# Attention and expert block, 16 batches: query store in two parts, another PSUM bank for one transpose, half of a selection moved

### What does this kernel compute?

```python
# attention, H = 16 heads of 8, LEFT, RIGHT = 64, 8
q, k, v = proj(Wq, bq), proj(Wk, bk), proj(Wv, bv)        # of _layernorm(x)
attn = jnp.einsum('bhld,bhrd->bhlr', q, k) * scale
dist = jnp.clip(jnp.arange(L)[None, :] - jnp.arange(L)[:, None], -LEFT, RIGHT) + LEFT
rel = jnp.einsum('bhld,lrd->bhlr', q, dist_emb[dist]) * scale
attn = jax.nn.softmax(attn + rel, axis=-1)
x = x + einsum('bhlr,bhrd->bhld', attn, v)(...) @ Wo.T + bo
# experts, x = _layernorm(x), 8 of them, 64 wide
logits = x @ gate_w.T
sel, rw = jnp.argmax(logits, -1), jax.nn.sigmoid(jnp.max(logits, -1))
for e in range(8):
    xs = x * (rw * (sel == e))[:, None]
    out = out + (xs @ w_up[e].T) * jax.nn.silu(xs @ w_gate[e].T) @ w_down[e].T
```

### What does the change do?

SyncE's queue stores the queries of i2 in two halves, each as soon as its half of QP is written, and ahead of the store of a result (out<-Y) instead of behind it; those who wait for the store wait for both halves. The transpose of the second norm's rows goes to bank BA instead of BC and waits for the first half of the query copies only. The selection of i1's keys is split: the half in BC runs ahead of the expert numbers' product, the half in BA where both were; ScalarE copies them in that order.

```diff
--- before.py
+++ after.py
@@ -320,7 +320,7 @@
                     if (due := last.count(NCH, NCH)) is not None:
                         sp.wait_ge(s_sc_full, due)
                         apart(sp, nxt)
-                    sp.wait_ge(s_qpd[nxt.par], nxt.half(16, 16))
+                    sp.wait_ge(s_qpd[nxt.par], nxt.half(32, 32))
                     apart(sp, nxt)
                     for a in range(4):
                         sp.dma_start(R[nxt.par][32 * a:32 * a + 32, :, :, :, :].rearrange(
@@ -338,22 +338,22 @@
                     load_xf(nxt3)
                 if cur.there():
                     load_xb(cur)
+                nxt2 = Batch(trip, u + 2)
+                if nxt2.there():
+                    if (due := nxt2.by(-2).half(64, 64)) is not None:
+                        sp.wait_ge(s_r[nxt2.par], due)
+                    for half in range(2):
+                        sp.wait_ge(s_qp, nxt2.count(2, half + 1))
+                        x = slice(2 * L * half, 2 * L * half + 2 * L)
+                        sp.dma_start(turned_q[nxt2.par].rearrange("a p x -> p a x")[:, :, x],
+                                     QP[:, :, :].rearrange("p a x -> p (a x)")[:, 0:4 * NG * L].rearrange(
+                                         "p (a x) -> p a x", a=4)[:, :, x]).then_inc(s_qpd[nxt2.par], 16)
                 late = Batch(trip, u - 2)
                 if late.there():
                     sp.wait_ge(s_yf, late.count(1, 1))
                     apart(sp, late)
                     sp.dma_start(out[bass.ds(late.b, 1), :, :].rearrange("o (t p) d -> p (o t) d", p=P),
                                  Y[late.par][:, :, :]).then_inc(s_y[late.par], 16)
-                nxt2 = Batch(trip, u + 2)
-                if nxt2.there():
-                    if (due := nxt2.by(-2).half(64, 64)) is not None:
-                        sp.wait_ge(s_r[nxt2.par], due)
-                        apart(sp, nxt2)
-                    sp.wait_ge(s_qp, nxt2.count(2, 2))
-                    apart(sp, nxt2)
-                    sp.dma_start(turned_q[nxt2.par].rearrange("a p x -> p a x"),
-                                 QP[:, :, :].rearrange("p a x -> p (a x)")[:, 0:4 * NG * L].rearrange(
-                                     "p (a x) -> p a x", a=4)).then_inc(s_qpd[nxt2.par], 16)
 
             run(sp, step_all)
             for par in range(2):
@@ -440,16 +440,19 @@
                     pe.wait_ge(s_kf, due)
                 select(BB, 1, slice(2 * L, NQK), range(NG), s_self_full)
 
-            def keys(bt):
-                if not bt.there():
-                    return
-                warm_up("keys", bt)
-                pe.wait_ge(s_qk16, bt.count(2, 2))
-                pe.wait_ge(s_qd, bt.count(2, 2))
-                if (due := bt.by(-1).count(2, 1)) is not None:
-                    pe.wait_ge(s_m16, due)
-                select(BA, 1, slice(L, 2 * L), (0, 1), s_selk_full)
-                select(BC, 1, slice(L, 2 * L), (2, 3), s_selk_full)
+            def keys(bt, half):
+
+                if not bt.there():
+                    return
+                if half == 1:
+                    warm_up("keys", bt)
+                    pe.wait_ge(s_qk16, bt.count(2, 2))
+                    pe.wait_ge(s_qd, bt.count(2, 2))
+                    select(BC, 1, slice(L, 2 * L), (2, 3), s_selk_full)
+                else:
+                    if (due := bt.by(-1).count(2, 1)) is not None:
+                        pe.wait_ge(s_m16, due)
+                    select(BA, 1, slice(L, 2 * L), (0, 1), s_selk_full)
 
             def pv(bt, half):
 
@@ -551,11 +554,9 @@
                     return
                 warm_up("x2_turn", bt)
                 pe.wait_ge(s_x2n, bt.count(2, 2))
-                if (due := bt.by(3).count(2, 2)) is not None:
+                if (due := bt.by(3).count(2, 1)) is not None:
                     pe.wait_ge(s_qd, due)
-                if (due := bt.by(2).count(1, 1)) is not None:
-                    pe.wait_ge(s_v, due)
-                turn(BC, lambda s, t: X2N[:, s, t, :], s_x2t_full)
+                turn(BA, lambda s, t: X2N[:, s, t, :], s_x2t_full)
 
             def queries(bt, half):
                 if not bt.there():
@@ -568,8 +569,6 @@
                 else:
                     if (due := bt.by(-1).count(1, 1)) is not None:
                         pe.wait_ge(s_v, due)
-                    if (due := bt.by(-4).count(1, 1)) is not None:
-                        pe.wait_ge(s_x2t, due)
                     select(BC, 0, slice(0, L), (2, 3), s_selq_full)
 
             def logits(bt):
@@ -632,10 +631,11 @@
                 score_chunk(m1, 14)
                 max_chunk(i0, 15)
                 score_chunk(m1, 15)
+                keys(i1, 1)
                 experts(m2)
                 max_turn(i0)
                 pv(m1, 0)
-                keys(i1)
+                keys(i1, 0)
                 keys_far(i1)
                 pv(m1, 1)
                 values(i1)
@@ -703,8 +703,8 @@
                     return
                 if (due := bt.by(-2).count(NCH, NCH)) is not None:
                     act.wait_ge(s_sc_full, due)
-                for half, bank in enumerate((BA, BC)):
-                    act.wait_ge(s_selk_full, bt.count(2, half + 1))
+                for half, bank in ((1, BC), (0, BA)):
+                    act.wait_ge(s_selk_full, bt.count(2, 2 - half))
                     copy(K4[bt.par][:, 2 * half:2 * half + 2, :],
                          bank[:, :].rearrange("p (g l) -> p g l", g=2), ACT.Identity,
                          bias=KB[:, 0:1]).then_inc(s_k4, 1)
@@ -726,7 +726,7 @@
                         act.wait_ge(s_zero, 1)
                     if (due := bt.by(-1).half(64, 64)) is not None:
                         act.wait_ge(s_z[1 - bt.par], due)
-                    if (due := bt.by(-1).half(16, 16)) is not None:
+                    if (due := bt.by(-1).half(32, 32)) is not None:
                         act.wait_ge(s_qpd[1 - bt.par], due)
                 act.wait_ge(s_selq_full, bt.count(2, half + 1))
                 copy(QP[:, :, 2 * L * half:2 * L * half + 2 * L].rearrange("p a (x z) -> p a x z", z=4)[:, :, :, 0],
@@ -766,7 +766,7 @@
                 if (due := bt.by(-1).count(2, 2)) is not None:
                     act.wait_ge(s_xm, due)
                 act.wait_ge(s_x2t_full, bt.count(1, 1))
-                copy(X2T[:, :, :], turned(BC), ACT.Copy).then_inc(s_x2t, 1)
+                copy(X2T[:, :, :], turned(BA), ACT.Copy).then_inc(s_x2t, 1)
 
             def turned_h(bt):
                 if not bt.there():
```

### Where does the old version spend its time?

The page is one execution under the profiler, slowest core; times in us unless marked ns, Lnnn a source line. Parts: engine busy times, 40 slices in busy tenths (PEclk is TensorE's granted clock), DMA queues, the critical chain, the costliest instruction groups (busy, mean ns, idle before and its releaser), DMA issues.

```text
span 542.8 us, 19461 instructions
## 1 busy us (share of the span) xinstructions
PE 464.3 (86%) x8190; PEld 387.6 (71%) x8190; DVE 397.0 (73%) x1036; ACT 283.1 (52%) x530; POOL 149.9 (28%) x248
## 2 busy tenths in 40 slices
PE   5677987898897988888888989898988888888787
PEld 2345767788795978687787869696978787777545
DVE  6436547688777887878788878888887878795653
ACT  1324464657283755747483828384756657345210
POOL 3402202233242314142332424241314141213110
PEclk8778998899899899999999999999999999999999
DMA  6154352252506061423426260707061523300000
GB/s 173 58 127 131 68 147 51 101 97 94 115 31 177 2 178 31 144 64 106 103 92 118 74 134 12 197 2 196 14 181 28 158 42 123 75 17 8 11 11 11
DMA packets 38967, 47.51 MB, mean 88 GB/s; under 512 B 7392, under 2 KB 20064, under 8 KB 38880
## 3 DMA queue, kind: packets, MB, share of 16 engines
q1 hardware_dynamic: 35808, 42.07, 29.3%
q10 hardware_dynamic: 3072, 4.20, 3.2%
HBM read 23.05 MB, written 18.87 MB: 77 GB/s over the span
## 4 chain that ended last, share of the span: by engine, by line
PE 61%; DMA 12%; issue 9%; DVE 6%; ACT 4%; SPq 4%; POOL 2%; ACTq 1%; DVEq 0%; POOLq 0%
PE SC L388 9%; PE MX L388 9%; PE MX L395 6%; PE PO L467 6%; PE SC L395 6%; DMA Z<-M 6%; DMA turned_q<-QP 6%; PE MX L370 4%; PE BA L374 2%; PE BA L376 2%; PE BA L375 2%; SPq L326 2%; SPq L335 2%; PE BB L374 2%; PE BB L376 2%
## 5 line engine op out<-in xcount | busy, mean ns | idle before, releaser
L1037 DVE TRANSPOSE_TENSOR_REDUCE MXR<-MX 128x16 f32<-128x512 f32 x256 | 177.3, 708 | 73.1 <-PE MX L395 70.6
L697 ACT ACTIVATE PT<-SC 128x512 f32<-128x512 f32 x256 | 145.7, 597 | 80.6 <-PE SC L395 78.8
L388 PE MATMUL MX<-Z,K 128*128 128x128 f16 x832 | 81.7, 221 | 25.1 <-issue 22.7
L388 PE MATMUL SC<-Z,K 128*128 128x128 f16 x832 | 82.0, 222 | 7.8 <-DMA Z<-M 4.5
L388 PEld LDWEIGHTS MX<-Z,K 128*128 128x128 f16 x832 | 54.4, 99 | 30.7 <-issue 24.8
L395 PE MATMUL SC<-R,TZ 128*128 128x64 f16 x1408 | 71.5, 193 | 0.0
L395 PE MATMUL MX<-R,TZ 128*128 128x64 f16 x1408 | 71.2, 193 | 0.0
L467 PE MATMUL PO<-PT,VS 128*32 128x256 f32 x1024 | 61.9, 382 | 2.6 <-DVE OT L987 2.2
L395 PEld LDWEIGHTS SC<-R,TZ 128*128 128x128 f16 x1408 | 59.6, 98 | 0.0
L395 PEld LDWEIGHTS MX<-R,TZ 128*128 128x128 f16 x1408 | 59.3, 98 | 0.0
L388 PEld LDWEIGHTS SC<-Z,K 128*128 128x128 f16 x832 | 51.2, 98 | 10.7 <-DMA Z<-M 6.0
(11 more groups left out here) (133 smaller groups left out, 1016.8 us busy)
## 6 DMA issues: line engine op xcount, KB each, us to landing
turned_q<-QP SPq DMA_DIRECT2D x16, 1024.0 KB, 6.0
R<-turned_q SPq DMA_DIRECT2D x64, 256.0 KB, 4.7
Z<-QD ACTq DMA_DIRECT2D x64, 64.0 KB, 2.4
XF<-in_x SPq DMA_DIRECT2D x16, 128.0 KB, 4.1
XB<-in_x SPq DMA_DIRECT2D x16, 128.0 KB, 3.7
out<-Y SPq DMA_DIRECT2D x16, 128.0 KB, 1.9
Z<-M SPq DMA_DIRECT2D x64, 2.0 KB, 4.8
WF<-in_w_all SPq DMA_DIRECT2D x1, 768.0 KB, 4.4
```

Of the source, the lines that this page charges most:

```text
L388: last = mm(bank[:, P * g:P * g + P], keys_of, Z[bt.par][:, :, g, QR * lb:QR * lb + QR], start=g == 0, stop=g == NG - 1 and not groups, sk ...
L697: copy(PT[bt.par][:, rt, :, QR * lb:QR * lb + QR], SC[n % 2][:, :].rearrange("p (h l) -> p h l", h=NH), ACT.Exp, scale=SCALE).then_inc(s_e ...
L1037: v.tensor_reduce(MXR[:, rt, :].rearrange("p (j g b) -> p g j b", j=4, b=8)[:, :, :, lb], MX[n % 2][:, :].rearrange("p (h l) -> p h l", l= ...
```

### How long did it take before?

| | us |
|---|---|
| median of three runs | 543.41 |
| profiled execution's own time | 544.58 |
| its span in the profile | 542.8 |
| TensorE matmuls busy | 464.3 (86%) |
| VectorE busy | 397.0 (73%) |
| ScalarE busy | 283.1 (52%) |
| GpSimd busy | 149.9 (28%) |

### Faster or slower?

New time over old: 0.957, so faster.

With the change the kernel takes 517.93 us (median, 516.16 to 519.20) against 542.87 us before, run beside it. The ratio is 0.957, with a 95% interval of 0.949 to 0.965: faster by 4.3%; the medians are 24.9 us apart. The ratios and intervals in this document leave out executions in a slower state of the chip, so they are not exactly the quotients of the medians. The profiled execution took 516.16 us, its span is 514.2 us; the span of the one before was 542.8 us. TensorE's matmuls are busy 458.2 us, or 89% of the span instead of 86%.

What follows compares the result with a forecast made beforehand. TensorE was taken to bound the steady steps apart from a few waits. A gain of 1.5 us in each of 15 steps, 22 us, from 543.4 us gave 521 us; predicted 522 us, range 510 to 536 us (8 in 10).

Steps and rivals of the forecast that it cites:

- The wait was for R: Before the first chunk of maxima, TensorE waits 1.46 us per step for R, whose load needs the landed store of QP.
- The distance by which R moves: R comes about 1.6 us earlier: store issued 0.3 us sooner, half landing 1.3 us sooner; the 1.46 us wait goes.
- the sum: Gain of 1.5 us in each of 15 steps, 22 us in all, taken from 543.4 us.
- The order of the stores: QP's store was issued behind the output's; issuing its second half ahead of it gains about 0.3 us.
- The transpose counted nothing: The transpose loses its 0.96 us wait, but the logits still wait for ScalarE's copy X2T; nothing counted.
- The early half of the keys: Fills the 0.45 us wait before the expert numbers, but TensorE reaches R's wait earlier; with earlier R at most 1.6 us.

### Why was the prediction right: the store's head start, with its size off?

**The main cause.** The time fell from 542.87 to 517.93 us because the relative term's queries reach TensorE sooner. They go from QP (the queries that ScalarE copied) to DRAM and back into R, and the first chunk of maxima of each batch waited for that R: 22.7 us in all in the trace of before. Now the first half is stored while ScalarE still copies the second. With this change of the store alone, and nothing else, the kernel took 517.79 us against 540.54 us, and the wait fell to 4.2 us. The change without its store took 534.28 us. So the store carries nearly all of the gain.

**The wait was for R.** The prediction read a wait for which the profile shows no releaser ("issue") as the wait for R, since R's load could start only when the store had landed. This held: the wait went with nothing but the store changed. SyncE's queue, which issues R's load, waited 74.8 us for the store in all in the trace of before and 42.4 us in that of the change.

**The distance by which R moves.** The prediction had R come 1.6 us earlier, 0.3 us of it by the order of the stores and 1.3 us because a half would land in 4.7 us instead of 6.0. This term was mis-sized: the halves landed in 3.0 to 3.3 us. From QP complete to the start of R's load it was 6.2 us on average before (12 steps of the trace, 5.2 to 7.0), 4.1 us with the whole change and 3.5 us with the store alone, so R moved by 2.1 and 2.7 us and not by 1.6. The time came out all the same, since a step can gain no more than the waits that hang on R. The prediction took the length of the half from a load of 128 KB (3.7 us). The store of 128 KB by the same queue stands in the profile of before too:

```profile
out<-Y SPq DMA_DIRECT2D x16, 128.0 KB, 1.9
```

A line between it and the store of 1024 KB (6.0 us) would have given an estimate of 3.7 us for the half, nearer to what was measured.

The Trainium skill, DMA: Bandwidth & Descriptors, section "Anatomy of one DMA — SWDGE (gpsimd) path", fits a DMA issued from GpSimd with about 2.0 us plus the bytes at 436 GB/s; an estimate by it is 3.2 us for 512 KB and 4.4 us for 1024 KB. The halves with a head start agree with it (3.0 to 3.3 us), although they are issued from SyncE, and two halves issued together do not (4.5 us). The whole store agrees in the kernel with only the order changed (median 4.4 us) and not in the one of before (6.0 us).

**A second wait that the sum left out.** Behind the load of R the same queue issues the write of the maxima into Z (Z<-M), for which the scores waited 3.5 us between 150 and 450 us in the trace of before. With the store alone it was 0.3 us. Together with the 14.6 us before the first chunk that is 1.8 us in each of 10 steps, and the steady step fell from about 29.0 to 27.1 us. The forecast 22 us were reached by the store alone (22.8 us).

**Fewer bytes per store are not why it lands sooner.** The prediction sized the gain by the bytes of one store and not by the time at which the first half leaves. With two halves that both start when the second is ready, the kernel took 544.18 us, slower than before, and R's load began 6.2 us after QP was complete. The only difference from the kernel that took 517.79 us is when the first half starts. The Trainium skill, DMA: Bandwidth & Descriptors, section "Bandwidth", has the rule to batch DMAs to 1 MiB or more; this pair agrees with it, as one store of 1024 KB in the same place took 536.09 us (on another chip, each compared with the kernel before beside it: 0.992 against 1.009). That rule is on bandwidth; here a half that left early was worth more.

**The order of the stores.** Forecast 0.3 us per step; with the order alone the kernel was 4.5 us faster, which is 0.3 us in each of 15 steps. The time agrees. In the trace R's load moved further, from 6.2 to 5.1 us after QP complete on average, because the store landed in 4.4 us instead of 6.0; that trace is of the fastest execution (531.07 us) and the one of before of a rather slow one (544.58 us), and no run told why the store landed sooner.

**The transpose counted nothing.** ScalarE's copy X2T was named as the later party. The transpose's wait of 13.8 us became one of 11.5 us before the logits. With the transpose put back and the rest of the change kept, the kernel took 514.30 us, so the transpose in BA gave nothing, and may cost some 3 us; that is not settled.

**The early half of the keys, and both small parts without the store.** The prediction held that without an earlier R they only bring TensorE to its wait sooner. This step missed: with the store as before, the early half of the keys and the moved transpose together took 534.28 us against 540.54 us, 0.5 to 1.4% faster, and the wait before the first chunk fell from 22.7 to 18.4 us instead of growing. It stays open which of the two parts does it, and whether they do it by way of the store, which landed in 4.9 us in that trace instead of 6.0. Beside the earlier store the early half of the keys seems to be worth 3.5 us (514.30 against 517.79 us, same chip, overlapping executions): the wait before the expert numbers fell from 6.1 to 0.7 us and the steady step from 27.1 to 26.83 us.

**The clock is not the main cause.** The trace of before has short stretches at the lower of the two levels of TensorE's clock (1.2 GHz): the granted clock is 0.50 from 102 to 104 us, after two us in which matmuls were busy for 1.06 us. The trace of the change has none after 60 us. The rows of the page (granted clock in tenths, 40 slices), for before, the change and the store alone:

```profile
PEclk8778998899899899999999999999999999999999
```

```profile
PEclk8779999999999999999999999999999999999999
```

```profile
PEclk8798998899999999999999999999999999999999
```

Between 60 and 120 us the granted clock is 0.94 before and 1.00 with the change, but also 0.94 with the store alone, which was as fast as the change. The longer executions of the kernel before do show a lower mean clock (546.06 us at 0.959, 535.87 us at 0.977). But of its 32 executions timed beside the experiments the four with the highest mean clock (0.978 to 0.987) took 537.2 to 540.5 us, and a second set of four of the change (0.977 to 0.980) took 517.4 to 522.0 us. At like clocks some 20 us of the gain remain.

### What carries over to other kernels?

Where data goes out to DRAM and comes back in another layout, measure from the last byte written to the first byte usable, and over all steps, since single steps here lay up to 1 us from their average. A part that can leave before the last part is ready shortens this path, while splitting without a head start lengthened it here (6.2 us against 5.1 for one store in the same place). A wait that the profile puts down to nothing is found by listing what the instruction waits for and changing one of those alone. An instruction released earlier gains nothing if the next one in line waits for an engine that is still busy with other work, as the logits did here: look at what follows before counting its wait as gain.

### What did the runs show of the hardware?

- Two stores of 512 KB, issued 0.5 us apart, landed in a median of 4.5 us each, and 6.2 us passed on average from the end of the copy into QP to the load that waits for both. With the first some 2 us ahead, each landed in 3.0 to 3.3 us.
- How long the copy Z<-QD on ScalarE's queue (four parts of 64 KB) took to land went with how it lay to the load of R on SyncE's queue (four parts of 256 KB). It landed in 2.4 us before and in 2.3 us with both halves stored late, where R's load began about 2 us behind it (medians of 12 steps); in 3.6 us with only the order of the stores changed, where it began 0.3 us behind; in 4.6 us with the change, where both began together (264.56 and 264.64 us in one step); and in 5.1 us with the store alone, where R's load began 0.8 us ahead. An early R goes with a late neighbour, and in the trace of the change Z was the last to come in 6 of 11 steps.
- One and the same store of 1024 KB landed in medians of 6.0, 4.9 and 4.4 us in three kernels. The first two issue it in the same order; no run told why they differ.
